# Attention and FFN block on eight cores: probabilities of two units kept, first scores issued ahead of second scores, value bursts and shift moved

**Profiler page.** How to read it: one execution, slowest core, us unless ns; L and a number is a source line. 1 busy time by engine, 2 the same in 40 slices (tenths; PEclk the granted TensorE clock), 3 DMA queues, 4 the chain that set the end, 5 groups by cost and what they waited for, 6 DMA issues and landing times.

```text
span 97.0 us, 2257 instructions; the slowest of 8 cores (94.1 to 97.0 us)
## 1 busy us (share of the span) xinstructions
PE 77.2 (80%) x636; PEld 40.5 (42%) x637; DVE 61.1 (63%) x136; ACT 53.4 (55%) x107; POOL 10.6 (11%) x36
## 2 busy tenths in 40 slices
PE   3969999864999989586985895999686995979900
PEld 1346442323242444242433452464333544669900
DVE  4004969984996787996997979955210236661680
ACT  3206759035434566776596668675989360557210
POOL 6300007600101001001001000013000000000020
PEclk9999999998555599999999999999999999999996
DMA  0896048770002011020020000000000000000003
GB/s 0 272 213 219 0 62 144 150 127 7 7 2 54 3 32 24 7 55 1 2 54 7 2 0 3 12 3 0 2 0 7 0 0 0 0 0 7 0 0 108
DMA packets 4295, 3.84 MB, mean 40 GB/s; under 512 B 572, under 2 KB 3772, under 8 KB 4284
## 3 DMA queue, kind: packets, MB, share of 16 engines
q1 hardware_dynamic: 4140, 3.44, 15.9%
q10 hardware_dynamic: 144, 0.26, 1.0%
HBM read 1.71 MB, written 0.26 MB: 20 GB/s over the span
## 4 chain that ended last, share of the span: by engine, by line
PE 63%; DVE 13%; issue 11%; DMA 5%; ACT 4%; DVEq 1%; ACTq 0%
PE ps_o L340 17%; PE ps_b L322 10%; PE ps_a L303 9%; DMA first<-first_in 5%; DVE neg_max L672 4%; PE ps_m L375 3%; ACT probs L569 2%; PE ps_a L353 2%; PE ps_b L259 2%; DVE sums_recip L720 2%; PE ps_a L269 2%; PE ps_m L367 2%; PE ps_a L440 1%; PE ps_b L252 1%; DVE o_rows L690 1%
## 5 line engine op out<-in xcount | busy, mean ns | idle before, releaser
L672 DVE TENSOR_REDUCE neg_max<-ps_a 128x1 f32<-128x512 f32 x64 | 40.6, 681 | 8.0 <-PE ps_a L303 8.0
L569 ACT ACTIVATE probs<-ps_b 128x512 f32<-128x512 f32 x60 | 32.7, 606 | 15.9 <-PE ps_b L322 15.9
L303 PE MATMUL ps_a<-k_stack,q_stack 64*128 64x512 bf16 x64 | 23.3, 423 | 1.1 <-DVE neg_max L672 0.9
L322 PE MATMUL ps_b<-q_stack,k_stack 64*128 64x256 bf16 x120 | 20.2, 291 | 3.4 <-ACT probs L569 1.8
L340 PE MATMUL ps_o<-probs,v_ones 128*32 128x256 f32 x256 | 18.0, 399 | 1.9 <-ACT o_raw L583 1.9
L322 PEld LDWEIGHTS ps_b<-q_stack,k_stack 64*128 64x128 bf16 x120 | 7.1, 97 | 10.6 <-issue 9.6
L340 PEld LDWEIGHTS ps_o<-probs,v_ones 128*32 128x32 f32 x256 | 7.5, 112 | 8.8 <-issue 6.4
L303 PEld LDWEIGHTS ps_a<-k_stack,q_stack 64*128 64x128 bf16 x64 | 6.2, 97 | 6.3 <-issue 5.3
L684 DVE RECIPROCAL recip<-ps_m 128x8 f32<-128x8 f32 x7 | 1.4, 202 | 7.0 <-PE ps_m L375 7.0
L820 POOL CAST max_parts<-neg_max 128x8 bf16<-128x8 f32 x7 | 1.3, 189 | 41.1 <-DVE neg_max L672 41.1
L367 PE MATMUL ps_m<-ident_bf,max_parts 128*16 128x128 bf16 x7 | 1.6, 232 | 4.1 <-DVE o_rows L690 3.9
(11 more groups left out here) (127 smaller groups left out, 100.5 us busy)
## 6 DMA issues: line engine op xcount, KB each, us to landing
q_stack<-q_parts SPq DMA_DIRECT2D x14, 64.0 KB, 2.3
k_stack<-k_parts SPq DMA_DIRECT2D x6, 128.0 KB, 3.4
w_int<-ffn_in SPq DMA_DIRECT2D x1, 576.0 KB, 7.4
pick<-pick_in SPq DMA_DIRECT2D x1, 384.0 KB, 5.4
later<-later_in SPq DMA_DIRECT2D x1, 320.5 KB, 6.5
xT<-xT_in ACTq DMA_DIRECT2D x1, 256.0 KB, 4.5
out<-result SPq DMA_DIRECT2D x2, 128.0 KB, 1.9
first<-first_in SPq DMA_DIRECT2D x1, 129.5 KB, 4.7
```

Source lines behind the costliest of these rows:

```text
L303: pe.matmul(ps_a[:, n % BANKS, :], q_stack[rows, half, g, j // 2, P * t:P * (t + 1)], k_stack[rows, p, :], start=True, stop=True).then_inc ...
L322: last = pe.matmul(b_bank(m)[:, HALF * i:HALF * (i + 1)], k_stack[rows, p, k0:k0 + P], q_stack[rows, half, g, j // 2, :], start=True, stop ...
L569: act.activation(probs[:, kp, j, :], b_bank(m), ACT.Exp, scale=SCORE_SCALE).then_inc(exp_done, 1)
L672: dve.tensor_reduce(neg_max[:, u % 2, j % 2, at:at + 1], ps_a[:, n % BANKS, :], AX.X, ALU.max, negate=True).then_inc(a_reduced, 1)
```

**Old kernel.**

| what | value |
|---|---|
| time, median of 3 | 97.62 us (97.36 to 98.68) |
| profiled execution's own time | 98.53 us |
| its span, slowest core (all cores) | 97.0 us (94.1 to 97.0) |
| PE busy, whole span | 77.2 us (80%) |
| DVE busy | 61.1 us (63%) |
| ACT busy | 53.4 us (55%) |
| granted TensorE clock, 23 to 25 / 25 to 31 / 36 to 78 us | 0.63 / 0.50 / 1.00 |
| PE busy, 25 to 31 / 41 to 46 / 46 to 51 us | 5.69 of 6 / 3.82 of 5 / 4.29 of 5 |
| DVE busy, 25 to 31 / 41 to 46 / 46 to 51 us | 5.67 of 6 / 4.04 of 5 / 4.61 of 5 |
| ACT, one exponential tile | 606 ns |

**Reference program.**

```python
qkv = q @ in_w.T + qkv_bias                     # q: (8, 512, 128), 16 heads of 8
scores = einsum('bhsd,bhtd->bhst', qh, kh) / scaling
weights = softmax(scores)
net = (weights @ vh) @ out_w.T + out_b
x = layernorm(x + net)
h = silu(x @ wg.T) * (x @ wu.T)                 # wg, wu, wd: int32 times 1/127, hidden 384
x = layernorm(x + h @ wd.T)
```

**Patch.**

`probs` holds two units. In each step TensorE issues first scores before second scores (lead 13 growing by 4, where it was 12 growing by 5). A unit's two value bursts come behind its second scores of step 7 and of step 3 of the next unit (they were at 6 and 2). `turn_shift` of the next unit stands at step 1, and its copy is on ScalarE at step 2 (it was on VectorE, and `turn_shift` two tiles behind the last maximum). VectorE finishes a unit's outputs at step 5, where it did at 7. Unit 0's shift is turned behind first-score tile 9 and copied by ScalarE and VectorE together; three filling matmuls stand before the unit loop.

```diff
-LEAD, GROWTH = 12, 5
+LEAD, GROWTH = 13, 4
-TURN_AFTER, KEEP_AFTER = 2, 1
-LAST_TURN, LAST_SHIFT = (UNITS - 2, 1), (UNITS - 2, 2)
+SPREAD_AT, FILL = 9, 3
+SHIFT_AT, KEEP_SHIFT_AT = 1, 2
+KEEP_AT, TURN_AT, FINISH_AT = 3, 6, 5
-        probs = sb("probs", [P, 2, J, S])
+        probs = sb("probs", [P, 2, 2, J, S])
...
# TensorE
                 if n < LEAD - 1:
                     keep_warm_in(ps_b[:, BANKS - 1, :], 1 if n else 2)
-            pe.wait_ge(ident_made, 1)
-            turn_shift(0, (v_kept, 1))
-            def score_ahead(n):
-                score_a(n)
-                v, a = divmod(n - TURN_AFTER, TILES)
-                v -= 1
-                if a == 0 and 0 < v:
-                    turn_shift(v, ...)
+                if n == SPREAD_AT:
+                    pe.wait_ge(ident_made, 1)
+                    turn_shift(0, (v_kept, 1))
+            keep_warm_in(ps_b[:, BANKS - 1, :], FILL)
             for m in range(UNITS * TILES):
                 u, s = divmod(m, TILES)
+                for n in range(scored_by(m), scored_by(m + 1)):
+                    score_a(n)
                 score_b(m)
-                for n in range(scored_by(m), scored_by(m + 1)):
-                    score_ahead(n)
-                if s == 2 and u >= 1:
-                    for kt in (2, 3):
-                        weigh_values(u - 1, kt)
-                if (u, s) == LAST_TURN:
-                    turn_shift(UNITS - 1, (o_rows_made, UNITS - 3))
-                if s == 6:
-                    for kt in (0, 1):
-                        weigh_values(u, kt)
-                if s == 6 and u >= 1:
-                    turn_outputs(u - 1, ...)
+                if s == SHIFT_AT and u + 1 < UNITS:
+                    turn_shift(u + 1, (shift_filled[0], 2) if u == 0 else (shift_kept, 1) if u == 1 else (o_rows_made, u - 1))
+                if s == 3 and u >= 1:
+                    for kt in (2, 3):
+                        weigh_values(u - 1, kt)
+                if s == TURN_AT and u >= 1:
+                    turn_outputs(u - 1, ...)
+                if s == 7:
+                    for kt in (0, 1):
+                        weigh_values(u, kt)
# ScalarE
-                if u >= 1:
-                    act.wait_ge(pv_done, 2 * (u - 1) + kp + 1)
-                act.activation(probs[:, kp, j, :], b_bank(m), ACT.Exp, scale=SCORE_SCALE
+                if u >= 2:
+                    act.wait_ge(pv_done, 2 * (u - 2) + kp + 1)
+                act.activation(probs[:, u % 2, kp, j, :], b_bank(m), ACT.Exp, scale=SCORE_SCALE
             keep_shift_rows(0, 0)
-            keep_shift_rows(0, 1)
             for m in range(UNITS * TILES):
                 exponential(m)
+                if s == KEEP_SHIFT_AT and u + 1 < UNITS:
+                    keep_shift(u + 1)
# VectorE
+                if n == SPREAD_AT + 0:
+                    keep_shift_rows(0, 1)
             for m in range(UNITS * TILES):
                 for n in range(scored_by(m), scored_by(m + 1)):
                     maxima(n)
-                    v, a = divmod(n - KEEP_AFTER, TILES)
-                    if a == 0 and v > 1:
-                        keep_shift(v - 1)
-                if s == 7 and u >= 1:
+                if s == FINISH_AT and u >= 1:
                     sums_inverse(u - 1)
                     finish_heads(u - 1)
-                if (u, s) == LAST_SHIFT:
-                    keep_shift(UNITS - 1)
```

More of the change, by code:

```diff
@@ L340, in weigh_values @@
                     last = pe.matmul(ps_o[OROWS * j:OROWS * (j + 1), 0:HALF], v_ones[:, g, kt, j, :],
-                                     probs[:, kp, j, HALF * i:HALF * (i + 1)], start=(kt == 0), stop=(kt == KT - 1))
+                                     probs[:, u % 2, kp, j, HALF * i:HALF * (i + 1)], start=(kt == 0), stop=(kt == KT - 1))
                 if i == 1:
@@ L353, in sum_probs @@
                     last = pe.matmul(ps_s[OROWS * j:OROWS * (j + 1), 0:HALF], all_ones[:, :],
-                                     probs[:, kp, j, HALF * i:HALF * (i + 1)], start=(kt == 0), stop=(kt == KT - 1))
+                                     probs[:, (UNITS - 1) % 2, kp, j, HALF * i:HALF * (i + 1)], start=(kt == 0), stop=(kt == KT - 1))
                 if kt == KT - 1:
@@ L451, in _ @@
                     keep_warm_in(ps_b[:, BANKS - 1, :], 1 if n else 2)
-            pe.wait_ge(ident_made, 1)
-            turn_shift(0, (v_kept, 1))
-            def score_ahead(n):
-                score_a(n)
-                v, a = divmod(n - TURN_AFTER, TILES)
-                v -= 1
-                if a == 0 and 0 < v:
-                    turn_shift(v, (shift_filled[0], 2) if v == 1 else (shift_kept, 1) if v == 2 else (o_rows_made, v - 2))
+                if n == SPREAD_AT:
+                    pe.wait_ge(ident_made, 1)
+                    turn_shift(0, (v_kept, 1))
+            keep_warm_in(ps_b[:, BANKS - 1, :], FILL)
             for m in range(UNITS * TILES):
                 u, s = divmod(m, TILES)
+                for n in range(scored_by(m), scored_by(m + 1)):
+                    score_a(n)
                 score_b(m)
-                for n in range(scored_by(m), scored_by(m + 1)):
-                    score_ahead(n)
-                if s == 2 and u >= 1:
-                    for kt in (2, 3):
-                        weigh_values(u - 1, kt)
-                if (u, s) == LAST_TURN:
-                    turn_shift(UNITS - 1, (o_rows_made, UNITS - 3))
-                if (u, s) == (G + 1, 3):
-                    turn_rows(0, (shift_kept, u + 1))
-                if s == 6:
-                    for kt in (0, 1):
-                        weigh_values(u, kt)
-                if s == 6 and u >= 1:
-                    turn_outputs(u - 1, (rows_kept, 1) if u == G + 1 else (shift_kept, u + 1)
-                                 if u < G + 1 else (shift_kept, UNITS - 1) if u == G + 2 else (o_rows_made, u - 1))
                 if (u, s) == (G + 2, 0):
@@ L484, in _ @@
                     project_out(0)
+                if s == SHIFT_AT and u + 1 < UNITS:
+                    turn_shift(u + 1, (shift_filled[0], 2) if u == 0 else (shift_kept, 1) if u == 1 else (o_rows_made, u - 1))
                 if (u, s) == (UNITS - 1, 1):
                     turn_x1(0, (o_rows_made, UNITS - 2))
+                if s == 3 and u >= 1:
+                    for kt in (2, 3):
+                        weigh_values(u - 1, kt)
+                if (u, s) == (G + 1, 3):
+                    turn_rows(0, (shift_kept, u + 1))
+                if s == TURN_AT and u >= 1:
+                    turn_outputs(u - 1, (rows_kept, 1) if u == G + 1 else (shift_kept, u + 1) if u < G + 2 else (shift_kept, UNITS - 1) if u == G + 2 else (o_rows_made, u - 1))
                 if (u, s) == (UNITS - 1, 6):
@@ L577, in keep_shift_rows, with keep_shift @@
                          ps_m[row:row + SHIFT_SLOTS, :]).then_inc(shift_filled[u], 1)
+            def keep_shift(u):
+                act.wait_ge(shift_turned, u + 1)
+                if u >= 3:
+                    act.wait_ge(shift_filled[u - 2], 16)
+                act.copy(shift_parts[:, u % 2, :], ps_m[0:SHIFT_ROWS, 0:P]).then_inc(shift_kept, 1)
             def keep_outputs(u):
@@ L602, in _ @@
                 exponential(m)
-                if s == 3 and u >= 1:
+                if s == KEEP_SHIFT_AT and u + 1 < UNITS:
+                    keep_shift(u + 1)
+                if s == KEEP_AT and u >= 1:
                     keep_outputs(u - 1)
@@ L673, in maxima, with keep_shift_rows @@
                                   negate=True).then_inc(a_reduced, 1)
-            def keep_shift(u):
+            def keep_shift_rows(u, hh):
+                half, g = place(u)
+                row = HEAD_ROWS * hh
                 dve.wait_ge(shift_turned, u + 1)
-                if u >= 3:
-                    dve.wait_ge(shift_filled[u - 2], 16)
-                dve.tensor_copy(shift_parts[:, u % 2, :], ps_m[0:SHIFT_ROWS, 0:P]).then_inc(shift_kept, 1)
+                dve.tensor_copy(q_stack[row:row + SHIFT_SLOTS, half, g, :, :].rearrange("c j s -> c (j s)"),
+                                ps_m[row:row + SHIFT_SLOTS, :]).then_inc(shift_filled[u], 1)
             def sums_inverse(u):
```

**Forecast.** No engine was taken as full; VectorE, idling behind TensorE's in-order waits, was expected to set the pace after the change. 97.6 - 3.0 - 0.8 - 0.5 gave about 93.4 us, range 91.3 to 96.2.

**Outcome.** The kernel now needs 4.5% less time.

The changed kernel takes 93.34 us (93.15 to 93.57, median of 4) where the kernel before takes 97.56 us in the same comparison. The ratio is 0.9545, with a 95% interval of 0.9468 to 0.9622: faster by 4.2 us.

What follows compares the result with a forecast made beforehand.

Steps and rivals of the forecast that it cites:

- VectorE sets the pace of the steady units: Units with maxima: eight maxima with gaps 5.1 us plus 0.7 us division, 5.8 to 6.0 us a unit; 3 us less.
- A second buffer of probabilities frees ScalarE: Unit loop: exponentials wait about 0.8 us a unit for the value burst to free probabilities; two units' space removes this.
- TensorE's wait at the turned shift: Unit loop: TensorE waits some 1.4 us for the previous unit's heads before turning the shift; the change removes it.
- The two misread waits: TensorE's waits in a unit, some 1.4 us before turning the shift and about 0.8 us for exponentials, both to be removed.
- The start gives 0.8 us: Kernel start: halving the two copies of unit 0's shift and turning it earlier gives about 0.8 us.
- a shorter stretch at 1.2 GHz 0.5 us: Behind the start's gap, 25 to 31 us: the slow-clock stretch may shorten or stay; counted as 0.5 us.
- Last two units and closing part keep their pace: End of kernel: the last two units, without maxima, and projection and FFN were to keep their pace.
- The path to a slower kernel: Second scores behind waiting first scores: slow clock returning or lasting costs two units 2.5 us each, near 99.8 us; slower 0.07.
- the start's two terms: Kernel start: 0.8 us from halved copies and an earlier turned shift, and 0.5 us from the stretch at 1.2 GHz.

**Why the prediction was right in its time and wrong in its main reason.**

**The main cause.** Most of the 4.2 us came because TensorE's value bursts, each 1.07 us of uninterrupted matmuls, stand one step later (7 and 3 for 6 and 2) and behind the turning of the outputs. With this schedule alone, and VectorE's division two steps earlier, the kernel before took 93.71 us instead of 97.41. The changed kernel with the bursts one step earlier took 95.69 us, and with the first burst ahead of the turning as well 102.21 us; that last loss may in part be due to the earlier division, which no run separates. The steady unit follows: 6.53 us before, 5.74 us changed, 6.10 and 7.18 us with the bursts put back in these two ways.

**How it works.** The engine takes its matmuls in program order: in the kernel with the bursts one step earlier, a burst that began at 42.54 us let the next first score start only at 43.54 us. The Trainium skill says the same in "PSUM — Partial Sum Buffer", section "Engine vs sequencer instructions": matmuls start and complete in program order; this trace agrees. What counts is what has been issued ahead of the burst. One more pair of scores there lets VectorE and ScalarE work through it (VectorE then starved for 0.32 us once a unit, where it starved twice with the bursts one step earlier, for 0.19 and 0.37 us), and the turned outputs ahead of it let VectorE divide meanwhile.

**VectorE sets the pace of the steady units: right in size, only in part in mechanism.** The forecast was 5.8 to 6.0 us a unit, measured 5.74. A turned shift now waits for GpSimd's split behind VectorE's last maximum. But VectorE is not full, and it does not pace the unit alone: in a unit of 5.61 us it was busy for 5.21 us and TensorE for 5.17 us, and once a unit VectorE still waited 0.32 us for a first score that stood behind a burst. Its shift copy put back cost 0.07 us a steady unit and about 0.5 us in all.

**A second buffer of probabilities frees ScalarE: wrong.** The prediction put 0.8 us a unit down to exponentials that wait for a burst to free their place. With one unit's buffer put back the kernel took 93.46 us, with the same unit of 5.74 us. ScalarE had waited for second scores that stood behind a burst, as the chain of the kernel before has it (start us, us, what):

```profile
40.32 1.07 PE ps_o L340 x16
41.39 0.21 PE ps_b L322
...
41.87 0.61 ACT probs L569
```

TensorE's own wait for that exponential was 0.46 us, not 0.8. The Trainium skill's "Perfetto Trace Analysis", section "Optimization Strategy", says that a gap repeating on the engine that should be saturated can mean too little buffer space; ScalarE's repeating gaps here did not come from that.

**The division was late, and so the shift: a symptom.** The prediction read TensorE's wait at the turned shift as 1.4 us a unit, which an earlier division gives back. The timeline of the kernel before gives 0.98 us, as TensorE still ran second scores behind 45.00 us:

```profile
45.00 0.27 PE L322 MATMUL ps_b<-q_stack,k_stack 64*128 64x256 bf16 x1
46.26 0.22 PE L367 MATMUL ps_m<-ident_bf,max_parts 128*16 128x128 bf16 x1 [0.98 <-DVE o_rows L690]
```

The division itself was late because the maximum ahead of it in VectorE's order waited for a first score behind the burst:

```profile
44.98 0.69 DVE L672 TENSOR_REDUCE neg_max<-ps_a 128x1 f32<-128x512 f32 x1 [0.64 <-PE ps_a L303]
45.59 0.20 DVE L684 RECIPROCAL recip<-ps_m 128x8 f32<-128x8 f32 x1
```

With the division alone back at its old step, the changed kernel took 93.01 us. With the bursts in their new places the late division no longer holds much up: TensorE's waits for it came to 0.5 us over three units, where they had been 2.9 us. (The two misread waits also left the prediction 4.3 us of TensorE work a unit; its busy time in the unit of 6.49 us was 5.05 us.)

**The start gives 0.8 us, and a shorter stretch at 1.2 GHz 0.5 us: not found in the time.** With the old start the kernel took 92.95 us, no more than with the new one. The first copies were halved, but the first exponential did not come sooner: 9.76 us behind the first maximum, where it was 9.48 us, because more work was put ahead of it. The stretch at 1.2 GHz did get shorter: the cores' mean granted clocks rose from 0.937 to 0.962 before to 0.957 to 0.981. Between the cores of one execution that goes with about the half microsecond forecast, but the new start seems to give it away again (no run isolates the stretch): with the old start, cores at 0.962 reached the third turned shift 24.7 to 25.0 us behind their first maximum, and with the new one cores at 0.981 needed 25.0 to 25.2 us.

**Last two units and closing part keep their pace: wrong in both, in opposite ways.** The last two units gained 1.85 us, since there too ScalarE had starved behind a burst; with the bursts one step earlier 1.63 us of it went back. The closing part lost 0.83 us, since the last unit's burst at step 7 stands ahead of the last sums; with it at step 6 the closing part was 19.28 us again instead of 20.09.

**The sum.** 93.4 us was forecast (its terms add to 93.3) and 93.34 measured, and that they agree so closely is luck. Of the terms only the steady units were near: 3.0 us forecast over five units, of which the three between the third and the sixth turned shift gave 2.4. The start's 0.8 us, which is not there, and the closing part's 0.83 us were made good by the 1.85 us of the last units. The path to a slower kernel, a longer stretch at 1.2 GHz, did not come, and the order of the scores that it hung on made no difference (93.30 us with second scores first); its price of 2.5 us in each of two units comes to 98.4 us on the forecast, and near the 99.8 us named only if the start's two terms are lost too. Left open: how the gain divides on the kernel before between the step of the bursts, the turning ahead of the first one and the earlier division, and between the two bursts of a unit, since none of these was moved singly there.

**What to carry to other kernels.**

When a long burst shares an in-order engine with short work that feeds two others, look at what has been issued ahead of it: one more tile for each consumer, and the small job that a third engine waits for, may be worth more than another buffer. A wait that names a late result can be the symptom of such a burst; undo one edit at a time before believing the name. A burst moved later in a loop is also later in its last round, so see what then stands ahead of the closing chain.

**What the runs showed of the hardware.**

Back-to-back maxima cost VectorE less than their own duration: six took 3.67 us, 0.61 us each, though the mean of one is 0.682 us, while two behind a pause took 1.29 us. So a pause in VectorE's stream costs more than the idle time that the profile shows, by some 0.07 us (0.682 less 0.61, an estimate). Within one execution of the changed kernel, cores with a mean granted clock of 0.981 reached the third turned shift 25.0 to 25.2 us behind their first maximum, and cores at 0.957 or 0.958 25.6 to 25.8 us: a longer stretch at 1.2 GHz goes with about half a microsecond there.
